# A state-space layer and a routed low-rank layer on eight cores: constants on ScalarE's queue, the last pass's first chunks summed in two parts, its last chunk in halves

## The edit

Three things are changed. The five loads of constants go from SyncE's queue to ScalarE's, ahead of everything else there. In the last pass, chunks 112, 113 and 114 are summed in two parts of 8 matmuls: part 0 uses the rank half that the copies k = 0 and 2 fill, and stands between the transposes k = 2 and 3 (chunks 112, 113) and behind transpose 3 (chunk 114); part 1 follows after copy 3. Chunk 127 is computed in two banks, a token half in each, added in two halves and stored by two transfers. The output banks of the last pass are numbered anew to match.

```diff
@@ -16,6 +16,7 @@
 GT = 256
 NC = 16
 NCK = NG * NC
+LAST = NCK - NC
 NDB = 32
 XW = 322
 R = 21
@@ -150,6 +151,7 @@
     t_h, t_sc, gv, ga = sem("t_h"), sem("t_sc"), sem("gate_v"), sem("gate_a")
     v_hs, v_hp, t_tr, s_ht = sem("v_hs"), sem("v_hp"), sem("t_tr"), sem("s_ht")
     t_o, v_y = sem("t_o"), sem("v_y")
+    t_oh, v_yh = sem("t_o_half"), sem("v_y_half")
     s_wr, t_a1, v_a1 = sem("s_wr"), sem("t_a1"), sem("v_a1")
 
     IDF = identf.ap()
@@ -265,7 +267,7 @@
         return 2 + n % NC if n >= NC and n % NC in (2, 3) else n % 2
 
     def out_bank(n):
-        return 4 + (n + 2) % 4
+        return 4 + (n + 2 if n < LAST else n) % 4
 
 
     def conv_after(g, i):
@@ -477,6 +479,17 @@
             wait_x(v, n)
         v.tensor_tensor(slot(n), slot(n), bank(cv_bank(n)), ALU.add).then_inc(v_x1, 1)
 
+
+    def vector_y_last(v):
+        n = NCK - 1
+        for b in range(2):
+            if b:
+                v.wait_ge(t_o, n + 1)
+            else:
+                v.wait_ge(t_oh, 1)
+            s = slot(n)[:, GT * b:GT * (b + 1)]
+            v.scalar_tensor_tensor(s, bank(out_bank(n) if b else 0, 0, GT), 2.0, s, ALU.mult, ALU.add).then_inc(v_yh, 1)
+
     def vector_y(v, n):
         v.wait_ge(t_o, n + 1)
         v.scalar_tensor_tensor(slot(n), bank(out_bank(n)), 2.0, slot(n), ALU.mult, ALU.add).then_inc(v_y, 1)
@@ -584,6 +597,9 @@
                 for c in range(FILL):
                     vector_x1(v, NC * (g + 1) + c)
             for i in range(NC):
+                if NC * g + i == NCK - 1:
+                    vector_y_last(v)
+                    break
                 vector_y(v, NC * g + i)
                 if g + 1 < NG:
                     for c in conv_after(g, i):
@@ -821,6 +837,36 @@
                              skip_group_check=True)
         m.then_inc(t_o, 1)
 
+
+
+    def tensor_out_part(t, n, part):
+        c = n % NC
+        if part == 0:
+            t.wait_ge(s_ht, 4 * (NG - 1) + 3)
+        else:
+            t.wait_ge(s_ht, 4 * NG)
+        for b in range(2):
+            for kr in range(4 * part, 4 * part + 4):
+                w = 32 * bt_home(c // 2) + (c % 2) * 16 + b * 8 + kr
+                m = t.matmul(bank(out_bank(n), GT * b, GT * (b + 1)), Bt_sb.ap()[:, 128 * w:128 * (w + 1)],
+                             HT.ap()[:, GT * kr:GT * (kr + 1)], start=(b == 0 and kr == 0), stop=(kr == 7),
+                             skip_group_check=True)
+        if part:
+            m.then_inc(t_o, 1)
+
+
+    def tensor_out_last(t):
+        n, c = NCK - 1, NC - 1
+        t.wait_ge(v_y, n - 3)
+        for b in range(2):
+            for kr in range(8):
+                w = 32 * bt_home(c // 2) + (c % 2) * 16 + b * 8 + kr
+                m = t.matmul(bank(out_bank(n) if b else 0, 0, GT), Bt_sb.ap()[:, 128 * w:128 * (w + 1)],
+                             HT.ap()[:, GT * kr:GT * (kr + 1)], start=(kr == 0), stop=(kr == 7))
+            if b == 0:
+                m.then_inc(t_oh, 1)
+        m.then_inc(t_o, 1)
+
     def prog_tensor(t):
         tensor_setup(t)
         for c in range(NC):
@@ -872,14 +918,22 @@
             if more:
                 tensor_conv(t, NC * (g + 1) + 1)
                 tensor_conv(t, NC * (g + 1) + 2)
+            if not more:
+                tensor_out_part(t, LAST, 0)
+                tensor_out_part(t, LAST + 1, 0)
             tensor_tr(t, g, 3)
+            if not more:
+                tensor_out_part(t, LAST + 2, 0)
+                for i in range(3):
+                    tensor_out_part(t, LAST + i, 1)
             if more:
                 tensor_conv(t, NC * (g + 1) + 3)
-            for i in range(NC):
+            for i in range(0 if more else 3, NC if more else NC - 1):
                 tensor_out(t, NC * g + i)
                 if more:
                     for c in conv_after(g, i):
                         tensor_conv(t, NC * (g + 1) + c)
+        tensor_out_last(t)
 
 
     def scalar_ln1(a, g):
@@ -905,6 +959,14 @@
     def scalar_x1b(a, n):
         a.wait_ge(v_x1, n + 1)
         a.copy(x1b_chunk(n % NC), slot(n).rearrange("p (b t j) -> p b t j", b=2, t=2)).then_inc(s_x1, 1)
+
+    def scalar_store_last(a):
+        n = NCK - 1
+        a.wait_ge(sty[n % NSTO], 16 * (n // NSTO))
+        for b in range(2):
+            a.wait_ge(v_yh, b + 1)
+            a.dma_start(out=y_out.ap()[n][:, GT * b:GT * (b + 1)], in_=slot(n)[:, GT * b:GT * (b + 1)]
+                        ).then_inc(sty[n % NSTO], 16)
 
     def scalar_store(a, n):
         a.wait_ge(v_y, n + 1)
@@ -943,6 +1005,11 @@
             assert AN[name] == n[0], name
             ins.then_inc(sa, 1)
 
+        a.dma_start(out=pcol.ap(), in_=pcol_in.ap()).then_inc(ld0, 16)
+        a.dma_start(out=cst.ap(), in_=cst_in.ap()).then_inc(ld0, 16)
+        a.dma_start(out=IDF, in_=identf_in.ap()).then_inc(ld0, 16)
+        a.dma_start(out=vcb.ap(), in_=vcb_in.ap()).then_inc(ld0, 16)
+        a.dma_start(out=identb.ap(), in_=identb_in.ap()).then_inc(ld0, 16)
         a.wait_ge(sv, VN["memsets"])
         a.activation(gcol.ap()[:, 29:30], EPSC, AF.Exp)
         a.wait_ge(ld0, 80)
@@ -1024,7 +1091,10 @@
                 cs = conv_after(g, i) if more else []
                 for c in cs:
                     scalar_state(a, n1 + c)
-                scalar_store(a, NC * g + i)
+                if NC * g + i < NCK - 1:
+                    scalar_store(a, NC * g + i)
+                else:
+                    scalar_store_last(a)
                 for c in cs:
                     scalar_x1b(a, n1 + c)
 
@@ -1130,16 +1200,11 @@
         y.dma_start(out=slot(n), in_=u_in.ap()[n]).then_inc(ldx[n % NLD], 16)
 
     def sync_refill(y, n):
-        y.wait_ge(sty[n % NSTO], 16 * (n // NSTO + 1))
+        y.wait_ge(sty[n % NSTO], 16 * (n // NSTO + (2 if n == NCK - 1 else 1)))
         if n + R < NCK:
             sync_load(y, n + R)
 
     def prog_sync(y):
-        y.dma_start(out=pcol.ap(), in_=pcol_in.ap()).then_inc(ld0, 16)
-        y.dma_start(out=cst.ap(), in_=cst_in.ap()).then_inc(ld0, 16)
-        y.dma_start(out=IDF, in_=identf_in.ap()).then_inc(ld0, 16)
-        y.dma_start(out=vcb.ap(), in_=vcb_in.ap()).then_inc(ld0, 16)
-        y.dma_start(out=identb.ap(), in_=identb_in.ap()).then_inc(ld0, 16)
         for t in range(2):
             for h in range(2):
                 y.dma_start(out=TOK0.ap()[:, 4096 * h + 2048 * t:4096 * h + 2048 * (t + 1)],
```

## What the kernel has to compute

```python
x = x + s4(layernorm(x))     # long convolution along the features, kernel K from small
                             # state-space constants (Lambda, p, q, Ct, Bp, step), plus D*u
x = x + ffn(layernorm(x))

def ffn(x):                  # K=64 experts of rank 16, 16 of them kept per token
    top_vals, top_idx = top_k(x @ Wr.T, 16)
    G = zeros(N, 64).at[rows, top_idx].set(softmax(top_vals))
    h = einsum('nd,krd->nkr', x, A)                    # A: 64 x 16 x 4096
    return 2 * einsum('nkr,kdr->nd', h * G[:, :, None], B)
```

## The kernel as it stood

| what | value |
|---|---|
| time, median of 3 runs | 718.27 us (715.94 to 718.57) |
| profiled execution, its own time | 713.69 us |
| its span, first to last instruction, slowest core (core 4) | 712.1 us |
| spans of the 8 cores | 703.0, 699.0, 707.0, 695.6, 712.1, 706.9, 704.5, 709.1 us |
| busy: TensorE / VectorE / ScalarE / GpSimd | 95% / 52% / 24% / 45% of the span |
| granted TensorE clock, core 4 | 0.988 of full speed |
| stores y_out, issue to landing: median of all 128 / of the 12 after 690 us | 4.8 / 2.1 us |
| constants, issue to landing: pcol, cst, identf, vcb, identb | 2.1, 2.6, 2.4, 2.4, 3.4 us |
| TOK loads (4 of 1 MB), issue to landing | 6.3 to 15.2 us |
| longest waits of TensorE from 0 to 150 us: for the weights Bt_sb / for an X1B copy / for the constants | 2.1 / 1.1 / 1.0 us |

### One profiled run, no edit

How to read it: one execution, slowest core, us unless ns; L and a number is a source line. 1 busy time by engine, 2 the same in 40 slices (tenths; PEclk the granted TensorE clock), 3 DMA queues, 4 the chain that set the end, 5 groups by cost and what they waited for, 6 DMA issues and landing times.

```text
span 712.1 us, 15269 instructions; the slowest of 8 cores (695.6 to 712.1 us)
## 1 busy us (share of the span) xinstructions
PE 673.4 (95%) x5045; PEld 484.9 (68%) x5084; DVE 370.8 (52%) x788; ACT 172.9 (24%) x399; POOL 320.2 (45%) x267
## 2 busy tenths in 40 slices
PE   7899999978889899999999999999999999999988
PEld 4866566854558655876668755875668865885577
DVE  4744575334664645465455645556455646451433
ACT  3523313023131321233131311232131312231100
POOL 0380135068166726376155916475347807581000
PEclk9899999999999999999999999999999999999999
DMA  8999999998308860399108850499018920650023
GB/s 227 211 170 171 322 169 167 203 328 233 86 17 229 275 191 1 94 300 266 54 13 260 281 159 1 148 269 293 2 33 287 293 101 0 198 189 16 1 89 149
DMA packets 54764, 115.64 MB, mean 162 GB/s; under 512 B 6112, under 2 KB 6432, under 8 KB 53536
## 3 DMA queue, kind: packets, MB, share of 16 engines
q1 hardware_dynamic: 31904, 64.33, 31.7%
q0 software_dynamic: 4352, 16.78, 14.6%
q10 hardware_dynamic: 18432, 33.56, 12.8%
HBM read 97.87 MB, written 33.55 MB: 185 GB/s over the span
## 4 chain that ended last, share of the span: by engine, by line
PE 68%; DMA 17%; DVE 5%; issue 4%; POOL 4%; ACT 1%; SPq 1%; DVEq 0%; POOLq 0%; ACTq 0%
PE B L778 26%; PE B L819 19%; PE B L790 5%; DMA Bt_sb<-bt_in 5%; DMA tokst<-u_tok 5%; DMA y_out<-ring 5%; PE B L629 2%; POOL xm L1043 2%; PE B L721 2%; POOL xnr L1045 2%; PE B L751 2%; PE B L758 1%; PE B L753 1%; PE B L752 1%; PE B L763 1%
## 5 line engine op out<-in xcount | busy, mean ns | idle before, releaser
L1043 POOL TENSOR_TENSOR xm<-ring,MbRb 128x512 f32<-128x512 f32 x112 | 146.2, 1305 | 236.0 <-ACT MbRb L895 114.9
L819 PE MATMUL B<-HT,Bt_sb 128*128 128x256 bf16 x2048 | 235.3, 273 | 3.1 <-DMA Bt_sb<-bt_in 2.1
L778 PE MATMUL B<-At_sb,X1B 128*128 128x512 bf16 x990 | 227.8, 380 | 4.2 <-ACT X1B L907 2.5
L819 PEld LDWEIGHTS B<-HT,Bt_sb 128*128 128x128 bf16 x2048 | 200.3, 98 | 28.9 <-issue 5.2
L778 PEld LDWEIGHTS B<-At_sb,X1B 128*128 128x128 bf16 x1024 | 99.1, 98 | 113.0 <-issue 7.9
L1045 POOL TENSOR_TENSOR xnr<-xm,MbRb 128x512 bf16<-128x512 f32 x112 | 146.7, 1310 | 16.1
L482 DVE SCALAR_TENSOR_TENSOR ring<-B,ring 128x512 f32<-128x512 f32 x128 | 87.6, 685 | 89.0 <-PE B L819 89.0
L478 DVE TENSOR_TENSOR ring<-ring,B 128x512 f32<-128x512 f32 x128 | 85.3, 680 | 44.6 <-PE B L763 43.8
L907 ACT CAST X1B<-ring 128x512 bf16<-128x512 f32 x128 | 77.1, 619 | 120.3 <-DVE ring L478 120.3
L315 DVE BATCH_NORM_STATS2 bns<-tokst 128x6 f32<-128x512 f32 x90 | 61.9, 692 | 83.2 <-DMA tokst<-u_tok 82.8
L903 ACT CAST state<-B 128x256 bf16<-128x256 f32 x120 | 44.5, 371 | 156.4 <-PE B L760 78.0
(11 more groups left out here) (170 smaller groups left out, 495.9 us busy)
## 6 DMA issues: line engine op xcount, KB each, us to landing
y_out<-ring ACTq DMA_DIRECT2D x128, 256.0 KB, 4.8
ring<-u_in SPq DMA_DIRECT2D x112, 256.0 KB, 5.3
tokst<-u_tok SPq DMA_DIRECT2D x90, 256.0 KB, 5.8
At_sb<-at_in POOLq DMA_DIRECT2D x8, 1024.0 KB, 18.4
Bt_sb<-bt_in POOLq DMA_DIRECT2D x8, 1024.0 KB, 27.0
TOK<-u_tok SPq DMA_DIRECT2D x4, 1024.0 KB, 11.2
TK<-u_tok SPq DMA_DIRECT2D x4, 1024.0 KB, 13.1
wrst<-wrt_in SPq DMA_DIRECT2D x1, 1056.0 KB, 18.4
```

The source lines that it names most:

```text
L778: m = t.matmul(bank(4 + k), x1b_tile(d, ti), At_sb.ap()[:, d * 1024 + 512 * half:d * 1024 + 512 * (half + 1)], start=(d == 0), stop=(d == ...
L819: m = t.matmul(bank(out_bank(n), GT * b, GT * (b + 1)), Bt_sb.ap()[:, 128 * w:128 * (w + 1)], HT.ap()[:, GT * kr:GT * (kr + 1)], start=(kr ...
L1043: p.tensor_tensor(halves(xm.ap()), halves(slot(n)), MEANB, ALU.subtract).then_inc(g_xm, 1)
```

## Measured

The changed kernel is slower, by 0.8%.

A forecast was written before the change was run, and what follows sets the result against it. TensorE, 95% busy, was taken to bound the kernel. From 718.27 us, the end won 2.3 (1.8 and some 0.5) and the start lost 0.5 net, giving about 716.5 us; the range was 712.5 to 720.5 us.

The forecast's parts named there:

- I put the constants 1 to 3 us later: Start: constants share DMA engines with 4 MB of TOK; part returns through earlier weights, net about 0.5 us lost.
- The strongest way to the other side: Start: small packets alternate with TOK's, constants and set-up 6 us later, ending at 722 us; slower had chance 0.11.
- the set-up is serial behind the constants: Start: TensorE's first set-up matmul waits for the constants, not TOK, so TOK up to 2.6 us earlier gains little at once.
- earlier token loads bring something back: Start: TOK up to 2.6 us earlier may bring weights forward, returning part of the constants' 1 to 3 us delay.
- The weights Bt_sb, which the forecast hoped to have earlier: After the start: earlier TOK may bring forward weights for which TensorE waited 2.1 us.
- gap and tail: End: filling TensorE's idle time around transpose 3 wins 1.8 us; halving the last chunk's addition and store, some 0.5 us.
- The 0.115 us for an output matmul: End: mean time of one output matmul, 29.38 / 256, used to time the 16 matmuls before transpose 3.
- the 2.1 us of the forecast: TensorE's wait for weights, which earlier token loads might shorten: 2.1 us.

## Looking back

### Why the prediction was wrong

The forecast was 716.5 us, likeliest no measurable change; the kernel went from 717.73 to 722.94 us. The main cause is the move of the constants: they land 15.2 us later on the mean of the cores (first use at 21.8 us instead of 6.6), TensorE's set-up waits for them, and with this move alone the kernel took 1.0166 times the time before, about 11.9 us more. With the changes at the end alone it took 0.9931 times, about 4.9 us less.

- **The step that failed: "I put the constants 1 to 3 us later", net 0.5 us lost.** They came 15.2 us later, and the term was 11.9 us. It was sized by stores that took 4.8 us beside other traffic and 2.1 alone. A store is one transfer; here five transfers stand in one queue, one behind the other. The sum should have gone by packets: 656 of them, 41 to an engine, and each waits for one packet of some 7.4 KB of the token loads (TOK): 0.42 us each, 17 us together. With the token loads held back until the constants were there, these landed by 5.6 us from the same queue; with the token loads in rows of 2 KB instead of 8 beside them they were first used at 12.4.
- **The strongest way to the other side had the mechanism, and not its size.** It let small packets alternate with TOK's large ones through all five transfers and put the constants 6 us late, the time at 722 us. The alternation is what the queues show (151 packets against 151, 169 against 169), but the delay was 15.2 us. The 722 us came out near 722.94 only since two misses offset each other: a larger delay, and a larger gain at the end; that is luck. The Trainium skill states the mechanism in "DMA: Bandwidth & Descriptors", section "Queues, rings and completion order": each DMA engine goes round-robin between the queue rows that have work, switching at packet boundaries. The trace agrees, with the two pairs of counts above.
- **That the set-up is serial behind the constants was right.** TensorE stood idle for 15.38 us ahead of its first matmul on them, and of the 15.2 us, 13.7 were left at the first router matmul of the last pass (pass 7).
- **That earlier token loads bring something back was not seen.** They were issued 2.6 us earlier, and pass 0 began (first router matmul, mean of 8 cores) 16.2 us later, more than the constants' own 15.2. The weights Bt_sb, which the forecast hoped to have earlier, were issued from 97.8 us on instead of 84.7. Whether the clock has a part in it is not shown: TensorE ran nothing from 10 to 20 us and was granted 0.54 of full speed from 20 to 30 us on the slowest core, but from the first use of the constants to pass 0 this core took 88.0 us, just as the slowest core of before did. "Issuing engines are not separate DMA queues" in the same page of the Trainium skill says that a second issuing engine saves only the time of issuing; here that time was 2.6 us of SyncE's, and no run shows a gain from it.
- **The end: gap and tail were sized right, a third term was missed.** Forecast was 1.8 us from the idle time that the early parts fill and 0.5 us from the halved last chunk, 2.3 in all; it gave 3.6 us on the mean of the cores, from the last pass's first router matmul to the end. The 0.115 us for an output matmul was a mean over two clocks. Kernel before, windows of TensorE (stretch, busy time and count, granted clock, DMA share, GB/s):

```profile
679.50:681.50 2.00, 1.97 (x10) 0.50 0.00 0
681.50:683.50 2.00, 2.00 (x17) 0.84 0.00 0
683.50:685.50 2.00, 2.00 (x21) 1.00 0.35 131
```

  After the idle time around the last transpose, the 256 matmuls began at half clock: 10 in the first 2 us instead of 21. They took 29.38 us on this core and 28.12 on the two cores of before whose clock stayed at 1.00. In the changed kernel the same stretch reads:

```profile
691.00:693.00 2.00, 1.63 (x15) 1.00 0.00 0
693.00:695.00 2.00, 2.00 (x21) 1.00 0.00 0
695.00:697.00 2.00, 2.00 (x21) 1.00 0.03 8
```

  So of 3.14 us up to the last addition, 29.38 - 28.12 = 1.26 are clock and 1.88 are filled idle time; the last addition and store give 0.6 more. On the two cores without the drop, pass 7 to the end took 54.5 us before and 52.0 in the changed kernel: 2.5 us, near the 2.3 of the forecast. On the other six it took 55.7 to 56.2 before. The kernel with the constants' move alone, whose end is the old one, shows the same: six cores with the drop at 55.8 to 57.3 us, two without it at 54.5. With the early parts no core had it.

What the passes take back is, by its size, largely waits for weights; no experiment moved the weights by themselves. Against the kernel before, the first router matmul is 16.2 us late in pass 0 and 12.8 in pass 2, 3.4 us less; between 85 and 290 us TensorE waited for the weights Bt_sb 4.5 us before and 1.5 in the changed kernel, on the mean of the 8 cores (the 2.1 us of the forecast were those of one core). With the move alone the lateness falls from 15.9 to 10.7 us, and the wait to 0.2. Against the kernel with only the constants put back it falls from 16.0 to 14.3, and the waits are 3.3 and 1.5. So the weights did give something back, though not by coming earlier: in the changed kernel the last of them landed at 159.1 us instead of 147.8, 11.3 later, for a TensorE that was 16.2 later.

What stays open is the exact share that is left at the end. By the timed runs it is 10.8 to 11.9 us of the 15: 0.8% slower with both changes against 0.7% faster without the move, and 1.66% slower with the move alone. By the traces it is 10.4 us at pass 7 with the move alone and 13.7 with both changes, each from one execution; the wait for Bt_sb alone lay between 1.3 and 6.7 us on the eight cores of the kernel before.

### What to carry to other kernels

Here a second queue didn't put a transfer beside the others but among them: packets of the two queues went one for one (169 for 169 in 4 us), so the few small packets on which a serial stage waits each paid for a large one (0.42 us). Count the packets for each DMA engine and multiply by the neighbour's packet time; put what is waited for first ahead of the bulk in the same queue, or hold the bulk back until it has landed. And look at the granted clock after a TensorE gap before a matmul's mean duration is used in a sum: a filled gap is worth its idle time and the slow stretch behind it.

### What the runs showed of the hardware that was not expected

- Two queues with work got equal packet counts at unequal sizes: 169 and 169 packets in 4 us, for 1.25 and 0.07 MB.
- A 10.5 KB transfer, issued 0.01 us after the first token load and on another queue, took 7.9 us to land instead of 2.1.
- TensorE's idle time of 1.89 and 0.87 us around the last four transposes of the kernel before was followed by half clock, that is 1.2 instead of 2.4 GHz, on six of the 8 cores and not on the other two; the 256 matmuls behind it took 29.38 us on the slowest core and 28.12 on those two.
